# Work of a causal-attention stage reordered on five engines, with the last low weight halves moved behind routing

## What was changed

ScalarE issues an exp of one column (`scalar_start`) before anything else, GpSimd writes the routing constants before its first tile, and `three_rows` (four small VectorE operations) goes from step 2 to step 3. TensorE turns the routing rows ahead of the logits' matmul and ScalarE copies them ahead of the probabilities; VectorE copies the logits right behind the scores. The context's statistics go from lag 8 to lag 4. VectorE's low halves (parts 9 to 12) leave steps 12 to 15 and stand behind the routing. The sums and scales of the ternary weights move by one step.

```diff
 def vector(dve):                                  # steps s of the stage
-                three_rows(dve, b_out[:], b_rest[:], b_rows, b_out_done, 1)
...
-            if live(s, 3 + POOL_PARTS, EXPERT_PARTS - POOL_PARTS):
-                late_low(dve, s - 3)
+            if live(s, 8):
+                t = s - 8
+                dve.wait_ge(logits_made, t + 1)
+                dve.tensor_copy(logits[:, t, :], logits_ps).then_inc(logits_copied, 1)
...
             if s == 3:
                 c.count_vector(dve)
+                three_rows(dve, b_out[:], b_rest[:], b_rows, b_out_done, 1)
...
-            if live(s, 8):
-
-                t, b = s - 8, s % 2
+            if live(s, 4):
+
+                t, b = s - 4, s % 2
+                arrived(dve, context_in, t)
                 dve.bn_stats(context_stats[:, b, :], ctx_rows[:, t, :]).then_inc(context_steps, 1)
...
 def scalar(act):
+            if live(s, 7):
+                t, kt = s - 7, (s - 7) % UN
+                act.wait_ge(z2_turned, t + 1)
+                if t >= UN:
+                    act.wait_ge(logits_made, t - UN + 1)
+                act.copy(zT[:, kt, :], ps_T[:, 2 * P:3 * P]).then_inc(z2_copied, 1)
             if live(s, 4):
...
 def tensor(pe):
+            if live(s, 7):
+                t, kt = s - 7, (s - 7) % UN
+                pe.wait_ge(z2_done, t + 1)
+                pe.wait_ge(xc_copied, 2 * min(s - 1, NT))
+                if t >= 1:
+                    pe.wait_ge(z2_copied, t)
+                pe.transpose(ps_T[:, 2 * P:3 * P], z2[:, kt, :], c.ident[:]).then_inc(z2_turned, 1)
             if live(s, 8):
...
 @block.gpsimd
             c.gpsimd(pool)
+            c.routing_constants(pool)
             attn.gpsimd(pool)
...
 @block.scalar
             attn.loads(act)
+            c.scalar_start(act)
             attn.scalar(act)
...
 @block.vector
             attn.vector(dve)
             routed.vector(dve)
+            for p in range(POOL_PARTS, EXPERT_PARTS):
+                attn.late_low(dve, p)
             tern.prepare_sums(dve)
-            tern.prepare_scales(dve)
             for s in range(moe.steps):
                 moe.vector(dve, s)
+                if s == 1:
+                    tern.prepare_scales(dve)
...
 @block.tensor
                 moe.tensor(pe, s)
-                if s == 0:
+                if s == 1:
 
                     tern.prepare_tensor(pe, [(attn.qk_copied, 2 * NT), (attn.v_copied, 2 * NT)])
```

More of the change, by code:

```diff
@@ L101, in setup @@
     half_pow = m.sb("half_pow", [P, 16])
+    first_exp = m.sb("first_exp", [P, 1])
     gate_cols = m.sb("gate_cols", [P, 4])
@@ L175, in load, with scalar_start @@
         act.dma_start(gate_cols[:], a["gates"].rearrange("(a n) -> a n", a=1).partition_broadcast(P)).then_inc(gates_in, 16)
+    def scalar_start(act):
+        act.wait_ge(filled, 1)
+        act.activation(first_exp[:], half_pow[:, 0:1], ACT.Exp)
     def scalar(act):
@@ L195, in setup @@
     stage.gpsimd, stage.load, stage.scalar, stage.basic_ready = gpsimd, load, scalar, basic_ready
+    stage.scalar_start = scalar_start
     stage.all_ready, stage.routing_constants = all_ready, routing_constants
@@ L384, in vector @@
                 dve.tensor_scalar(var_eps2[:, b, :], mean_var2[:, kt, 1:2], EPS, None, ALU.add).then_inc(norm2_steps, 1)
-            if live(s, 8):
-                t = s - 8
-                dve.wait_ge(logits_made, t + 1)
-                dve.tensor_copy(logits[:, t, :], logits_ps).then_inc(logits_copied, 1)
             if s == 3:
                 c.count_vector(dve)
+                three_rows(dve, b_out[:], b_rest[:], b_rows, b_out_done, 1)
             if live(s, 4):
@@ L426, in vector @@
                 dve.bn_aggr(context_mv[:, t, :], context_stats[:, b, :]).then_inc(context_steps, 1)
-        dve.wait_ge(context_steps, 2 * NT)
-        dve.tensor_scalar(context_var[:], context_mv[:, :, 1], EPS, None, ALU.add).then_inc(context_steps, 1)
+            if s == NT + 4:
+                dve.wait_ge(context_steps, 2 * NT)
+                dve.tensor_scalar(context_var[:], context_mv[:, :, 1], EPS, None, ALU.add).then_inc(context_steps, 1)
     def gpsimd(pool):
@@ L457, in gpsimd @@
                                    ALU.pow).then_inc(rstd2_done, 1)
-            if s == 0:
-                c.routing_constants(pool)
         pool.wait_ge(context_steps, 2 * NT + 1)
@@ L484, in scalar @@
                 t, kt = s - 7, (s - 7) % UN
[L485 to L488, removed]
+                act.wait_ge(z2_done, t + 1)
                 act.copy(z_rows[:, t, 0:D], z2[:, kt, :]).then_inc(high_done, 1)
@@ L525, in tensor @@
             if s == 3:
-                pe.wait_ge(b_out_done, 5)
+                pe.wait_ge(b_out_done, 1)
                 c.count_tensor(pe)
@@ L577, in tensor @@
                     mm.then_inc(probs_turned, 1)
[L578 to L584, removed]
             if live(s, 1):
@@ L597, in tensor @@
                 pe.wait_ge(oT_copied, t + 1)
+                if t == 0:
+                    pe.wait_ge(b_out_done, 5)
                 pe.matmul(ps_out[:, P:2 * P], oT[:, b, :], woT, start=True, stop=False)
```

## The program it belongs to

```python
x = x + tanh(g_xattn[0]) * L0_xattn(layernorm(x), ctx, ctx)      # causal, 16 heads of 8
x = x + tanh(g_ffn[0])   * L0_moe(layernorm(x))                  # 8 experts, top 2
x = x + tanh(g_xattn[1]) * L1_xattn(ctx, layernorm(x), mask)     # 16 heads of 64
x = x + tanh(g_ffn[1])   * L1_ternary_ffn(layernorm(x))

def L0_xattn(q, k, v):        # per head
    score = einsum(q wq + bq, k wk + bk) / sqrt(8);  score = where(causal, score, -inf)
    return softmax(score) @ (v wv + bv) @ wo + bo

def L0_moe(x):
    logits = x @ gate_w.T;  top_v, top_i = top_k(logits, 2)
    return sum over experts e of weight_e * ((silu(x @ wg[e].T) * (x @ wu[e].T)) @ wd[e].T)
```

## Baseline

| | before |
|---|---|
| time, median of 3 runs | 391.82 us (389.72 to 391.96) |
| the profiled execution, its time | 393.12 us |
| its span, slowest core (6) | 391.4 us (385.3 to 391.4 on the eight cores) |
| PE, DVE, ACT, POOL busy | 80%, 72%, 63%, 50% |
| granted PE clock in 50 to 65 us | 1.00 |
| granted PE clock in 70 to 100 us | 0.50 |
| PE busy in 80 to 95 us | 1.99 of 15 us |
| PE busy in 105 to 150 us | 45.00 of 45 us |
| issue of the last five weight loads | 64.27 to 80.08 us |
| first routing operation on DVE | 82.23 us |

### Its profile

How to read it: one execution, slowest core, us unless ns; L and a number is a source line. 1 busy time by engine, 2 the same in 40 slices (tenths; PEclk the granted TensorE clock), 3 DMA queues, 4 the chain that set the end, 5 groups by cost and what they waited for, 6 DMA issues and landing times. The chain is left out here.

```text
span 391.4 us, 9446 instructions; the slowest of 8 cores (385.3 to 391.4 us)
## 1 busy us (share of the span) xinstructions
PE 312.3 (80%) x3295; PEld 227.1 (58%) x3295; DVE 280.6 (72%) x698; ACT 247.4 (63%) x660; POOL 194.1 (50%) x231
## 2 busy tenths in 40 slices
PE   0769888611999999336889999999999999897652
PEld 0446656511577777214567677777877777666521
DVE  2586868687488777426577878889899988966463
ACT  0567777514466665124779896979989898874232
POOL 4477867323533320138665756857586464602120
PEclk9998998555799999955989999999999999998655
DMA  4613223383222240100000000000000000000000
GB/s 127 209 53 102 83 71 102 100 212 92 40 56 54 52 47 28 34 20 11 5 15 3 8 10 2 15 4 15 2 16 8 3 8 1 8 2 9 3 7 21
DMA packets 12228, 16.22 MB, mean 41 GB/s; under 512 B 1955, under 2 KB 9254, under 8 KB 12182
## 3 DMA queue, kind: packets, MB, share of 16 engines
q1 hardware_dynamic: 9718, 12.53, 10.9%
q0 software_dynamic: 1248, 2.56, 3.5%
q10 hardware_dynamic: 1216, 0.53, 0.5%
HBM read 13.05 MB, written 2.56 MB: 40 GB/s over the span
## 5 line engine op out<-in xcount | busy, mean ns | idle before, releaser
L1076 POOL TENSOR_TENSOR perceiver_rnorm<-perceiver_square_sums,half_pow 128x8 f32<-128x8 f32 x48 | 78.7, 1647 | 29.8 <-DVE perceiver_square_sums L1215 29.6
L1107 ACT ACTIVATE probs<-bank,perceiver_neg_peak 128x128 f32<-128x128 f32 x128 | 45.2, 369 | 2.9 <-DVE perceiver_neg_peak L1151 2.5
L1225 PE MATMUL bank<-w_h,perceiver_z_h 128*128 128x256 bf16 (+1 forms) x144 | 42.8, 297 | 3.5 <-POOL perceiver_z_l L1070 2.2
L1215 DVE TENSOR_REDUCE perceiver_square_sums<-perceiver_squares 128x8 f32<-128x512 f32 x48 | 31.5, 681 | 18.1 <-ACT perceiver_squares L1133 18.1
L1226 PE MATMUL bank<-w_l,perceiver_z_h 128*128 128x256 bf16 (+1 forms) x144 | 42.6, 296 | 0.0
L1227 PE MATMUL bank<-w_h,perceiver_z_l 128*128 128x256 bf16 (+1 forms) x144 | 42.5, 295 | 0.0
L836 POOL DMA_INDIRECT experts_rows_blk<-z_out,row_of x23 | 22.2, 963 | 37.6 <-PE bank L866 26.0
L1199 DVE SCALAR_TENSOR_TENSOR perceiver_qk_n<-perceiver_rnorm,bank 128x512 f32<-128x512 f32 x48 | 31.8, 682 | 6.5 <-POOL perceiver_rnorm L1076 6.4
L1133 ACT ACTIVATE perceiver_squares<-bank 128x512 f32<-128x512 f32 x48 | 27.7, 618 | 5.2 <-PE bank L1227 5.0
L1058 POOL DMA_INDIRECT perceiver_expert_y<-sorted_y,slot x16 | 15.9, 992 | 23.9 <-DMA sorted_y<-experts_rows_blk 20.2
L1107 ACT ACTIVATION_READ_ACCUMULATOR probs<-bank,perceiver_neg_peak 128x1 f32 x128 | 26.6, 207 | 0.0
(11 more groups left out here) (256 smaller groups left out, 898.1 us busy)
## 6 DMA issues: line engine op xcount, KB each, us to landing
attention_raw<-split_w SPq DMA_DIRECT2D x16, 480.0 KB, 3.4
sorted_y<-experts_rows_blk SPq DMA_DIRECT2D x23, 64.0 KB, 1.5
ternary_raw<-tern_w SPq DMA_DIRECT2D x1, 768.0 KB, 6.1
z_out<-z_rows SPq DMA_DIRECT2D x8, 64.0 KB, 3.4
perceiver_w_out<-perc_out SPq DMA_DIRECT2D x1, 512.0 KB
out<-xres SPq DMA_DIRECT2D x8, 64.0 KB, 1.5
experts_rows_blk<-z_out,row_of POOLq DMA_INDIRECT x23, 2.8
ctx_rows<-ctx ACTq DMA_DIRECT2D x1, 320.0 KB, 8.4
```

Source lines behind the costliest of these rows:

```text
L1076: pool.tensor_tensor(rnorm[:, b], square_sums[:, b], c.half_pow[:, 0:8], ALU.pow).then_inc(rnorm_done, 1)
L1107: act.activation(probs[:, b, u], scores[:, u // 2, u % 2, :], ACT.Exp, bias=neg_peak[:, b, u:u + 1], accum_out=sums[:, b, u:u + 1]).then_i ...
L1215: dve.reduce_sum(square_sums[:, b], squares[:, b].rearrange("p (h d) -> p h d", d=D1), AX.X).then_inc(reduced, 1)
L1225: pe.matmul(out, s_h, w_h[:, cols], start=True, stop=False)
```

## Measured

Run time went up by 1.5%.

| | before | after |
|---|---|---|
| time, median of 4 runs | 391.77 us (389.72 to 391.96) | 397.67 us (395.94 to 398.43) |
| ratio to before, 95% interval | | 1.0146 (1.0103 to 1.0189) |
| span, slowest core | 391.4 us (core 6) | 396.7 us (core 0) |
| median span of the eight cores | 387.35 us | 393.4 us |
| first routing operation, median of 8 cores | 79.3 us | 72.2 us |

The kernel became 1.5% slower (1.0% to 1.9%). A ratio and its interval leave out the few executions of a slower state of the chip, and the ratio is not the quotient of the two medians. The medians over the eight cores are taken from the timelines of one profiled execution of each kernel; the slowest core of before starts its first layer norm 2 us later than most others (5.96 us, where six cores have at most 3.88), so single cores are compared with care.

A forecast was written before the change was run, and what follows sets the result against it. The prediction took a chain of attention steps, VectorE's routing and the first gather as the bound, its shifts reaching the end: 391.8 - 7.5 removed + 11.7 added = 396.0 us, range 391.0 to 400.5.

The forecast's parts named there:

- The added term: From routing to experts: first gather 11 us later behind the delayed stores, plus 0.7 us for shared DMA engines; 11.7 us.
- the gathers' sharing of the DMA engines: At the gathers: the later stages' loads now share the DMA engines with them, 0.7 us added, an estimate.
- The start of the stores: SyncE's queue: the last load goes out at 97.9 us, behind three low halves, and the eight stores follow it.
- the stores' own time: SyncE's eight stores of routing rows: 3.84 us to issue, to 102.3, landing some 3 us later, near 105.
- The removed terms: Attention stage up to the routing: start 2.5 us, steps 7 and 8 2 us, tail 3 us; routing 7.5 us earlier.
- The tail: Steps 13 to 15: low halves no longer stand between logits' copies, and context statistics follow; 3 us saved.
- The turn of the routing rows and the logits' copy: Steps 7 and 8: TensorE's 0.88 us wait for the turned rows' copy and the late logits' copy go; 2 us saved.
- The start: First steps: the 1.28 us table load and three_rows (first cast 1.85 us) leave the path; about 2.5 us saved.

The follow-up runs named there:

- the start alone: Kernel before with only the early exp, the routing constants ahead of the first tile and three_rows in step 3: 391.85 us, ratio 1.0018.

## Review

### Why the prediction was right in its outcome and where its terms were off

**Main cause.** The kernel is 1.5% slower because four low halves of later weights were moved behind the routing while SyncE's in-order queue stayed as it was. Its last three weight loads wait for these low halves and the stores of the routing rows stand behind those loads, so the first gather waits for the stores. The move alone, made in the kernel before, took it from 391.5 to 404.0 us; the whole change without the move took 387.35 us. The moved work itself is a small part of it, 1.6 us on the way from the routing to the experts. With the low halves left behind the routing, but SyncE's stores and later loads put ahead of the three loads and the three casts that need those loads moved out of the experts' way, the kernel took 387.41 us. The prediction named this chain and gave 396.0 us in a range of 391.0 to 400.5; 397.67 was measured.

**The added term, 11.7 us, was too small.** From the first routing operation to the first product of the experts 19.3 us pass before and 33.6 us after (differences of the medians of eight cores): 14.2 us. (Core by core the median after is 32.9 us, which would make it 13.6.) The way to the first gather grew by 13.2 us, where the prediction had 11, and the way from there to the first product by 1.0 us (7.6 to 8.6), where it had 0.7 for the gathers' sharing of the DMA engines, an estimate for which it showed no row. The start of the stores was placed well: 88.14 us in a kernel whose routing ends 10.2 us earlier than the profiled core of before, that is 98.3 us on the prediction's scale, where it had 98.4. What was too small is the stores' own time. On the profiled core their issue took 4.32 us instead of 3.84, and the first gather came 4.6 us behind the last issue (97.03 less 92.46), where some 3 us had been assumed. Over the eight cores this last wait is 2.4 to 5.1 us, and over 4.5 us on four of them. The stores now follow three loads of 480 KB directly, with the DMA engines 95% busy from 90 to 95 us; but so they do in the kernel with the low halves' move alone, where the wait is 2.4 to 3.6 us. So the loads ahead do not explain the longer wait by themselves, and it stays open. The Trainium skill says on the page "DMA: Bandwidth & Descriptors", in "Issuing engines are not separate DMA queues", that transfers started by different engines run on the same 16 DMA engines and interleave. One gather that took 8.3 us to land beside the three loads, where the median was 2.7, in the kernel with stores, later loads and casts rearranged, agrees.

**A second chain was missed.** The same three loads also feed ScalarE's casts of parts 13 to 15, which stand ahead of its first copy for the experts. It cost nothing extra in the changed kernel, where the casts end at 95.2 us and the gathered rows are turned at 102.3. But it would have held the experts anyway. With the stores alone put ahead of the loads the kernel took 396.15 us, no clear gain. With the later stages' loads ahead too it took 393.87 us, although the first gather came 13 us earlier than in the changed kernel. With the casts moved as well it took 387.41 us.

**The removed terms, 7.5 us together, measured 7.1 us** (first routing operation, 79.3 to 72.2, medians), but that they agree so well is in part luck. Split along the stage:

- The tail, predicted at 3 us with the context's statistics: from the last tile's scores to the routing 19.2 us pass before and 16.8 after, 2.4 us. The low halves' move alone made the routing start 2.1 us earlier, and 2.4 us in the presence of the rest.
- The turn of the routing rows and the logits' copy, predicted at 2 us for steps 7 and 8: 2.2 us. The time between the scores of tiles 4 and 6 fell from 13.8 us to 11.6 us in every kernel that has this part. TensorE's idle time of 0.88 to 1.00 us in front of the layer norm's transpose is gone from the rows of these steps. No kernel had this part alone.
- The start (the table load and the slow cast of `three_rows`), predicted at 2.5 us, was sized too large. Both did go from the first steps, but the first tile's scores came at 17.0 us instead of 18.1: 1.1 us. With the start alone it was 0.1 us, and the kernel took 391.85 us beside 390.91 us, a ratio of 1.0018 (0.9978 to 1.0059). What it had gained by tile 4, 0.8 us, was lost where TensorE's clock fell: on the six cores whose granted clock fell between 45 and 60 us tiles 4 to 6 took 15.5 us instead of 13.8.
- The clock, which the prediction did not have as a term, filled the gap: 1.4 us. From the first tile's scores to the fifth's 23.3 us pass before and 21.9 after. Before, four of eight cores had a fall of the granted clock between 24 and 33 us and took 23.4 us, and the other four took 21.9 us. In the changed kernel every core had a granted clock of 1.00 from 10 to 60 us in the profiled execution, to within 0.01. Why the clock fell is open. TensorE's waits of steps 7 and 8 cannot be the reason for the falls between 24 and 33 us, since the first of them comes after 40 us; that they let it fall near 45 to 55 us is argued and not shown, as a core of the kernel before had the same wait and kept its clock.

**The sum.** 14.2 us added and 7.1 removed make 7.1 us at the first product (98.7 to 105.8, medians). The prediction had all of it reach the end, as TensorE is busy without a gap from 105 us on. In the times 5.9 us were measured, with an interval of 4.0 to 7.4 us by the ratio. The median core's span grew by 6.05 us. The 1.2 us between are smaller than the spread of the cores (6 us within the profiled execution of before) and are left open. The prediction's 4.2 us lay below because, at the first product, its added term was 2.5 us too small and its removed one 0.4 us too large.

The kernel with everything but the low halves' move is 1.2% faster than before (0.4% to 1.9%), so the rest of the change is worth keeping.

### What to carry to other kernels

When work that frees a buffer is moved, follow the semaphore it raises to every queue that waits for it, and then read what stands behind that wait in program order: here the moved work took 4.7 us of VectorE's time and made the way from the routing to the experts 14.5 us longer. Where a load that has to wait stands ahead of an urgent store in one queue, put the store first, but do not count on the gain alone: here it gained nothing clear until the two other things that hung on the same loads were moved too. Where one chain is cut, look for the next that hangs on the same event before counting the gain: with the stores and later loads already ahead, moving the three casts gave 6.5 us more (393.87 to 387.41 us). A gain at the start of a pipelined stage should be followed tile by tile and core by core, as a slower clock later in the stage can take it back: one such fall cost 1.4 to 1.6 us here.

### What the runs showed of the hardware

- The granted clock of TensorE fell from 1.00 (2.4 GHz) towards 0.5 (1.2 GHz) inside a busy stage. On core 1 with the start alone the stretch of 45 to 50 us has 0.66; in the 5 us before TensorE was busy 4.00 us, with one idle wait of 1.00 us ahead of 42.72. The same core of the kernel before was busy 4.00 us in the same stretch, with a wait of 1.00 us ahead of 43.48, and had 1.00 from 45 to 50 us. Such a fall cost 1.6 us between tiles 4 and 6 (15.5 instead of 13.8), and one between 24 and 33 us cost 1.4 to 1.5 us by tile 4 (23.4 instead of 21.9). Between 10 and 60 us, six of eight cores of the kernel before fell to between 0.66 and 0.80 in some stretch of 5 us; in the changed kernel, in the one without the low halves' move and in the one with the casts moved, no core fell below 0.99.
- The table load of ScalarE takes 1.28 us in both kernels, wherever it stands. The Trainium skill's page "ScalarE: Activation LUTs", section "What ACT_TABLE_LOAD costs", gives about 1283 ns for it, and the trace agrees. The page adds a drain of about 1380 ns for each switch; on every core of every kernel here ScalarE's next operation starts 0.01 us behind its first load, so the measured cost on its path is 1.28 us.
- A VectorE operation of 0.35 us took 1.91 us beside a GpSimd operation of 1.89 us. In the kernel with the start alone, core 7:

```profile
12.28 1.89 POOL L445 TENSOR_TENSOR attention_k_wide<-attention_kT,head_mask 128x1024 f32<-128x1024 f32 x1
12.35 1.91 DVE L417 TENSOR_SCALAR attention_z<-xres,attention_mean_var,attention_rstd 128x128 f32<-128x128 f32 x1 [0.67 <-POOL attention_rstd L459]
...
15.72 0.35 DVE L417 TENSOR_SCALAR attention_z<-xres,attention_mean_var,attention_rstd 128x128 f32<-128x128 f32 x1 [0.66 <-POOL attention_rstd L459]
```

  The layer norm's scaling, started 0.07 us later at 12.35, ended at 14.26, behind it; at 15.72, with GpSimd free, it took 0.35. By the Trainium skill's page "SBUF — State Buffer", section "SBUF: two separate sides", the pair of ports that these two engines share is an exclusive lock held for the whole instruction; the rows agree. The cast of `three_rows` fits too: in step 2, where it begins 0.13 us after the same GpSimd operation, it took 1.83 to 1.85 us on all 16 cores of the two kernels that have it there; in step 3, with no such operation beside it, it took 0.20 us on all 48 cores of the other six.
